# Differential attention beside an expert layer: second exponentials and projected output stay in PSUM, small sums of squares go to GpSimd

**Profiler page.** The page is one execution under the profiler, slowest core; times in us unless marked ns, Lnnn a source line. Parts: engine busy times, 40 slices in busy tenths (PEclk is TensorE's granted clock), DMA queues, the critical chain, the costliest instruction groups (busy, mean ns, idle before and its releaser), DMA issues.

```text
span 2738.5 us, 36455 instructions
## 1 busy us (share of the span) xinstructions
PE 2036.4 (74%) x8373; PEld 1153.2 (42%) x8514; DVE 2501.6 (91%) x10040; ACT 1626.9 (59%) x3349; POOL 1572.9 (57%) x918
## 2 busy tenths in 40 slices
PE   5676767777777777877777777787877777786755
PEld 2353434444444444434434444443434444344432
DVE  7966999999999999999999999999999999997775
ACT  3554655656666665656666665565656666574544
POOL 3733565665655656565665656566565665655255
PEclk8888989889889887989898898888989898898876
DMA  3000000000000000000000000000000000000000
GB/s 141 1 1 1 1 1 3 1 3 0 1 2 0 2 0 2 0 0 2 0 3 0 3 0 1 2 0 3 0 1 2 0 2 0 2 1 0 3 2 2
DMA packets 5671, 13.17 MB, mean 5 GB/s; under 512 B 1040, under 2 KB 4240, under 8 KB 4816
## 3 DMA queue, kind: packets, MB, share of 16 engines
q1 hardware_dynamic: 5520, 11.75, 1.2%
HBM read 9.65 MB, written 2.10 MB: 4 GB/s over the span
## 4 chain that ended last, share of the span: by engine, by line
DVE 61%; PE 19%; ACT 9%; issue 9%; POOL 1%; DVEq 0%; DMA 0%; POOLq 0%; SPq 0%; ACTq 0%
DVE w_buf L956 13%; DVE a_att L997 7%; DVE x_all L1010 6%; DVE rest L890 4%; DVE neg_max L985 3%; ACT e_buf L642 3%; DVE cands_a L915 3%; DVE top L894 2%; DVE cands_b L922 2%; PE s_ps L450 2%; DVE top L887 2%; DVE mix L993 2%; PE att_m L520 2%; PE s_ps L446 2%; PE att_m L544 2%
## 5 line engine op out<-in xcount | busy, mean ns | idle before, releaser
L813 POOL TENSOR_TENSOR p_acc<-p_acc,w_buf 128x1024 f32<-128x1024 f32 x448 | 1067.0, 2382 | 713.2 <-DVE w_buf L956 712.5
L642 ACT ACTIVATE e_buf<-s_ps,bias 128x1024 f32<-128x1024 f32 x512 | 572.7, 1119 | 313.1 <-PE s_ps L450 285.1
L956 DVE SCALAR_TENSOR_TENSOR w_buf<-s_ps,thr,e_buf 128x1024 f32<-128x1024 f32 x448 | 571.0, 1275 | 28.2 <-ACT e_buf L642 26.9
L446 PE MATMUL s_ps<-select_sb,high_midT 128*128 128x512 bf16 x883 | 313.1, 426 | 159.0 <-DVE w_buf L956 113.6
L450 PE MATMUL s_ps<-select_sb,lowT 64*128 64x512 bf16 x1024 | 343.4, 419 | 0.5 <-issue 0.4
L997 DVE SCALAR_TENSOR_TENSOR a_att<-e_att,mix 128x256 f32<-128x256 f32 x256 | 297.1, 1200 | 4.5
L781 POOL TENSOR_TENSOR out_scale<-mean_sq,minus_half 128x2 f32<-128x2 f32 x128 | 90.1, 704 | 342.3 <-DVE mean_sq L1003 342.1
L528 PE MATMUL att_s<-xlT,t_sb 128*128 128x256 f32 x1024 | 277.9, 419 | 6.9 <-ACT t_sb L694 4.0
L1010 DVE SCALAR_TENSOR_TENSOR x_all<-r_sb,out_scale,x_all 128x128 f32 (+1 forms) x256 | 255.2, 1037 | 4.1 <-POOL out_scale L781 2.3
L699 ACT ACTIVATE e_att<-att_s,neg_max 128x256 f32<-128x256 f32 x512 | 235.2, 478 | 33.3 <-DVE neg_max L985 33.3
L537 PE MATMUL att_m<-ident_sb,a_att 128*128 128x128 f32 x512 | 99.4, 326 | 185.7 <-DVE a_att L997 127.6
(11 more groups left out here) (100 smaller groups left out, 4102.9 us busy)
## 6 DMA issues: line engine op xcount, KB each, us to landing
out<-x_all SPq DMA_DIRECT2D x16, 128.0 KB, 1.8
x_all<-x SPq DMA_DIRECT2D x1, 1792.0 KB, 20.1
wqa_sb<-wq_a SPq DMA_DIRECT2D x1, 1024.0 KB, 7.7
wka_sb<-wk_a SPq DMA_DIRECT2D x1, 1024.0 KB, 9.7
wva_sb<-wv_a SPq DMA_DIRECT2D x1, 1024.0 KB, 11.7
woT_sb<-woT SPq DMA_DIRECT2D x1, 1024.0 KB, 13.7
wn_sb<-wvT SPq DMA_DIRECT2D x1, 1024.0 KB, 15.9
wq_sb<-wq SPq DMA_DIRECT2D x1, 512.0 KB, 4.8
```

The costliest lines, as they stand in the source:

```text
L446: mm(s_ps[:, h % 2, half], high_midT[:, n.odd(), h, :], select_sb[:, half], start=True, stop=False)
L642: go(e_buf[:, h % 2, :], s_ps[:, h % 2, :], ACT.Exp, bias=bias[:, n.odd(), h:h + 1]).then_inc(exp_done, 1)
L813: nc.gpsimd.tensor_tensor(p_acc[:, n.odd(), :], p_acc[:, n.odd(), :], w_buf[:, added.odd(), :], ALU.add).then_inc(head_added, 1)
L956: v.scalar_tensor_tensor(dst, s_ps[:, h % 2, :], thr[:, n.odd(), h:h + 1], e_buf[:, h % 2, :], ALU.is_ge, ALU.mult).then_inc(mask_done, 1)
```

**Starting point.**

- median of three runs: 2732.4 us
- span of the profiled execution: 2738.5 us
- TensorE matmul busy: 2036.4 us (74%)
- VectorE busy: 2501.6 us (91%)
- ScalarE busy: 1626.9 us (59%)
- GpSimd busy: 1572.9 us (57%)
- VectorE's share of the chain that ended last: 61%
- TensorE's share of that chain: 19%
- VectorE, mean_sq (L1003), 128 instructions: 21.0 us busy, 6.6 us idle before
- ScalarE, r_sb copy (L719), 128 instructions: 49.2 us busy
- GpSimd, out_scale (L781), 128 instructions of 128x2: 90.1 us busy

**Computes.**

```python
x = x + 0.5 * ffn(layernorm(x), ...)     # 8 heads, top-16 keys, 1024 experts in reach
x = x + attn(layernorm(x), ...)
x = x + 0.5 * ffn(layernorm(x), ...)

# attn, per batch and head (d_head 128, V 256 wide, 256 queries and keys):
A1 = Q1 @ K1.T * scaling ; A2 = Q2 @ K2.T * scaling
attn = softmax(A1) - lam * softmax(A2)
O = attn @ V
O = O / sqrt(mean(O * O) + EPS) * rms_scale * (1 - LAMBDA_INIT)
out += O @ Wo[head].T
```

**Modification.** The second exponential of each query tile is written back over its scores in PSUM instead of into SBUF, and VectorE combines it from there with the first one, which stays in SBUF. So the next head's scores wait for that combination instead of for the exponentials. The scalar factors for it are made by one tensor_scalar per query tile. The copy of the projected output from PSUM to SBUF by ScalarE is gone: VectorE adds it to x straight from PSUM, the projection moves from stage 8 to stage 9, and in its unit that addition stands ahead of the mask. yT gets a second buffer. The square of the first denominator and its addition to the mean square move from VectorE to GpSimd; EPS and the mean's divisor are folded into the scale of the Square and into the output weights.

```diff
-AFTER_MASK = (2, 4, 9)
+AFTER_MASK = (2, 4)
-PE_STAGES = ("normalize", 0, 1, 5, 6, 7, 8)
+PE_STAGES = ("normalize", 0, 1, 5, 6, 7, 9)
...
-        e_att = sb("e_att", [P, 4, 2 * P])
+        e_att = sb("e_att", [P, 2, 2 * P])
-        yT = sb("yT", [P, 2 * P])
+        yT = sb("yT", [P, 2, 2 * P])
... TensorE
                 elif stage == 1:
                     reach(pe, t_ready, a + 1)
-                    reach(pe, att_exp, a)
+                    reach(pe, a_ready, a)
...
-                elif stage == 8:
-                    att_m_free((r_ready, a + 1))
+                elif stage == 9:
+                    att_m_free((att_added, a + 1))
... ScalarE
                 elif stage == 3:
                     reach(act, neg_max_ready, a + 1)
-                    for c in range(4):
-                        q, b = c // 2, c % 2
-                        last = go(e_att[:, c, :], att_s[:, q, b * 256:(b + 1) * 256], ACT.Exp,
-                                  bias=neg_max[:, c:c + 1],
-                                  accum_out=z_att[:, q, b:b + 1])
+                    reach(act, z_sq_ready, a)
+                    for q in range(2):
+
+                        first_scores, second_scores = att_s[:, q, 0:256], att_s[:, q, 256:512]
+                        go(e_att[:, q, :], first_scores, ACT.Exp, bias=neg_max[:, 2 * q:2 * q + 1],
+                           accum_out=z_att[:, q, 0:1])
+                        last = go(second_scores, second_scores, ACT.Exp, bias=neg_max[:, 2 * q + 1:2 * q + 2],
+                                  accum_out=z_att[:, q, 1:2])
...
                         last = go(squares[:, q, :], att_m[:, q * 256:(q + 1) * 256], ACT.Square,
-                                  accum_out=sq_sum[:, q:q + 1])
+                                  scale=(2 * DIM_HEAD * EPS) ** -0.5, accum_out=sq_sum[:, q:q + 1])
...
-                elif stage == 8:
-                    reach(act, r_mm, a + 1)
-                    reach(act, att_added, a)
-                    go(r_sb[:, :, :].rearrange("p q d -> p (q d)"), att_m[:, 0:256], ACT.Copy).then_inc(r_ready, 1)
... GpSimd
+                elif stage == 4:
+                    reach(pool, att_exp, a + 1)
+                    nc.gpsimd.tensor_tensor(z_sq[:, h % 2, :], z_att[:, :, 0], z_att[:, :, 0],
+                                            ALU.mult).then_inc(z_sq_ready, 1)
                 elif stage == 8:
+                    reach(pool, sq_ready, a + 1)
+                    nc.gpsimd.tensor_tensor(mean_sq[:, :], sq_sum[:, :], z_sq[:, h % 2, :],
+                                            ALU.add).then_inc(mean_sq_ready, 1)
                     reach(pool, mean_sq_ready, a + 1)
+                    reach(pool, att_added, a)
                     inverse_root(out_scale[:, :], mean_sq[:, :]).then_inc(out_scale_ready, 1)
... VectorE
                     reach(dve, att_exp, a + 1)
-                    inverted = step(v.reciprocal(rz_att[:, :], z_att[:, :, 1]))
-                    v.scalar_tensor_tensor(eps_z[:, h % 2, :], z_att[:, :, 0], EPS, z_att[:, :, 0],
-                                           ALU.mult, ALU.mult)
-                    use(inverted)
-                    use(step(v.scalar_tensor_tensor(mix[:, :], z_att[:, :, 0], neg_lam[:, h:h + 1],
-                                                    rz_att[:, :], ALU.mult, ALU.mult)))
+                    use(step(v.reciprocal(rz_att[:, :], z_att[:, :, 1])))
+                    for q in range(2):
+                        mixed = step(v.tensor_scalar(mix[:, q:q + 1], z_att[:, q, 0:1], neg_lam[:, h:h + 1],
+                                                     rz_att[:, q:q + 1], ALU.mult, ALU.mult))
+                    use(mixed)
                     reach(dve, aT_mm, a)
                     for q in range(2):
-                        last = v.scalar_tensor_tensor(a_att[:, q, :], e_att[:, 2 * q + 1, :], mix[:, q:q + 1],
-                                                      e_att[:, 2 * q, :], ALU.mult, ALU.add)
+                        last = v.scalar_tensor_tensor(a_att[:, q, :], att_s[:, q, 256:512], mix[:, q:q + 1],
+                                                      e_att[:, q, :], ALU.mult, ALU.add)
                     last.then_inc(a_ready, 1)
-                elif stage == 8:
-                    reach(dve, sq_ready, a + 1)
-
-                    v.scalar_tensor_tensor(mean_sq[:, :], sq_sum[:, :], 1.0 / (2 * DIM_HEAD),
-                                           eps_z[:, h % 2, :], ALU.mult, ALU.add).then_inc(mean_sq_ready, 1)
                 elif stage == 9:
                     reach(dve, out_scale_ready, a + 1)
-                    reach(dve, r_ready, a + 1)
+                    reach(dve, r_mm, a + 1)
                     for q in range(2):
                         xt = x_rows(j * 2 + q)
-                        last = v.scalar_tensor_tensor(xt, r_sb[:, q, :], out_scale[:, q:q + 1], xt,
+                        last = v.scalar_tensor_tensor(xt, att_m[:, q * P:(q + 1) * P], out_scale[:, q:q + 1], xt,
                                                       ALU.mult, ALU.add)
```

More of the change, by code:

```diff
@@ L180, in build @@
         ascale = sb("ascale", [P, 2])
-        r_sb = sb("r_sb", [P, 2, P])
         xl = sb("xl", [P, 2, P])
@@ L185, in build @@
         neg_max = sb("neg_max", [P, 4])
-        e_att = sb("e_att", [P, 4, 2 * P])
+        e_att = sb("e_att", [P, 2, 2 * P])
         z_att = sb("z_att", [P, 2, 2])
         rz_att = sb("rz_att", [P, 2])
-        eps_z = sb("eps_z", [P, 2, 2])
+        z_sq = sb("z_sq", [P, 2, 2])
         mix = sb("mix", [P, 2])
@@ L275, in build @@
         r_mm = sem("r_mm")
-        r_ready = sem("r_ready")
         sq_ready = sem("sq_ready")
+        z_sq_ready = sem("z_sq_ready")
         mean_sq_ready = sem("mean_sq_ready")
@@ L510, in attention @@
                     reach(pe, xl_ready, Count(j, 1, 1))
-                    att_m_reader[0] = (r_ready, a)
+                    att_m_reader[0] = (att_added, a)
                     att_m_free((xlT_ready, Count(j, 1, 1)))
@@ L549, in attention @@
                     for q in range(2):
-                        last = mm(att_m[:, q * 256:(q + 1) * 256], yT[:, q * P:(q + 1) * P], wn_sb[:, h, 0:256],
-                                  start=True, stop=True)
+                        last = mm(att_m[:, q * 256:(q + 1) * 256], yT[:, h % 2, q * P:(q + 1) * P],
+                                  wn_sb[:, h, 0:256], start=True, stop=True)
                     last.then_inc(o_mm, 1)
-                elif stage == 8:
-                    att_m_free((r_ready, a + 1))
+                elif stage == 9:
+                    att_m_free((att_added, a + 1))
                     for q in range(2):
-                        last = mm(att_m[:, q * P:(q + 1) * P], yT[:, q * P:(q + 1) * P], wn_sb[:, h, 256:384],
-                                  start=True, stop=True)
+                        last = mm(att_m[:, q * P:(q + 1) * P], yT[:, h % 2, q * P:(q + 1) * P],
+                                  wn_sb[:, h, 256:384], start=True, stop=True)
                     last.then_inc(r_mm, 1)
@@ L707, in attention @@
                     reach(act, yT_mm, a + 1)
-                    go(yT[:, :], att_m[:, 0:256], ACT.Copy).then_inc(yT_ready, 1)
+                    reach(act, r_mm, a - 1)
+                    go(yT[:, h % 2, :], att_m[:, 0:256], ACT.Copy).then_inc(yT_ready, 1)
                 elif stage == 7:
@@ L1036, in attention_weights @@
                     wo_half = woT_sb[:, :, :].rearrange("p (h e) d -> p e h d", e=2)[:, e]
-                    last = v.tensor_scalar(wo_half, wo_half, rms_sb[:, e:e + 1], 1.0 - LAMBDA_INIT,
+                    last = v.tensor_scalar(wo_half, wo_half, rms_sb[:, e:e + 1], (1.0 - LAMBDA_INIT) * EPS ** -0.5,
                                            ALU.mult, ALU.mult)
```

**After the run.** Run time went up by 1.8%.

The changed kernel takes 2788.8 us (2774.3 to 2796.8) against 2734.4 us before: a ratio of 1.0185, 95% interval 1.0151 to 1.0219. It is slower by 1.5 to 2.2%, though VectorE's busy time fell by 351.6 us. Where less than 2% counts as the same, the interval lies on both sides of that line; it leaves no room for faster.

The account below looks back on a forecast made before the run. The prediction took VectorE, busy for 91% of the span, to bound the kernel. It took 475 us of savings from 2732 us and gave back some 120 us, for 2380 us, range 2280 to 2480.

Parts of the forecast that it names:

- VectorE waits for GpSimd, and a PSUM input ends that: Combination and additions to x: a PSUM input for each cuts 297 to 108 us and 255 to 72 us.
- 475 us less work on VectorE: VectorE's total saving: combination 189 us, additions to x 183, eps_z 46, mean_sq 21 and 7 of waiting, mix some 30.
- nearly all of it on the bounding engine: Of the saving of about 475 us, nearly all was said to fall on VectorE, though not all would reach the end.
- some 120 us given back: Allowance of some 120 us for TensorE's tightness, scores waiting for the combination, and SBUF-only instructions meeting GpSimd more often.
- TensorE becomes almost as tight as VectorE: TensorE, busy 2036 us, was to become almost as tight as VectorE, at about 2030 us.
- The way to the other side: Scores' wait and held bank stall TensorE 4 us per head, 128 heads; with GpSimd's instructions about 2750 us; slower: 0.02.

**Why the prediction failed.**

**Main cause of the slowdown.** The change puts two new waits into attention's loop, and the larger is the wait of a head's scores for the combination of the head before, which now reads the scores' PSUM banks. Put alone into the kernel before, that wait cost 330 us (2737.0 to 3067.3 us), where the combination takes 1263 ns a half and not 480. A kernel in which neither new wait exists (scores waiting for the exponentials only, the combination reading a constant PSUM bank, x added after the mask from an SBUF copy) takes 2502.8 us. It keeps the rest of the change, GpSimd's new instructions among it, so these are not what made the kernel slower. The four combinations:

| | addition to x from an SBUF copy | directly from PSUM |
|---|---|---|
| scores wait for the exponentials only | 2502.8 us | 2673.4 us |
| scores wait for the combination | 2778.5 us | 2788.8 us (the change) |

Alone, the wait of the scores costs 276 us, the direct addition 171 us; together 286 us. They are not additive: with either in place VectorE already stands idle for about 500 us (481.9 and 523.1 us, against 222.4 with neither), and the second then adds little. Against the 232 us that the rest of the change brings, 286 us leave it 54 us slower.

**Right: VectorE waits for GpSimd, and a PSUM input ends that.** The prediction read this from a combination of 2.46 us beside a GpSimd addition of 2.38 us. In the means, the combination fell from 1200 to 480 ns (423 was forecast), the addition to x from 1037 to 343 ns (281 forecast); busy time fell by 184.9 and 178.0 us, where 189 and 183 were forecast. The spread shows the cause more plainly than the means (shortest/median/longest in ns, behind the count; before, then after):

```profile
L997 DVE SCALAR_TENSOR_TENSOR a_att<-e_att,mix x256: 470/485/2660, 153.2 to 2627.3; 128x256 f32<-128x256 f32 x128
...
L1003 DVE SCALAR_TENSOR_TENSOR a_att<-att_s,mix,e_att x256: 473/480/485, 151.8 to 2668.4; 128x256 f32<-128x256 f32 x128
```

At least half of the combinations took no longer before than all of them do now: the 185 us saved were waiting, not work. In the timeline of before, a pair of them took 0.88 us with no GpSimd addition running beside it and another pair 4.95 us beside two such additions in a row. The Trainium skill, "SBUF — State Buffer", section "Who interferes with whom", says that a VectorE instruction with two SBUF inputs contends with a GpSimd instruction that reads SBUF, and one with a single SBUF input, outside its two-port modes, doesn't. These groups agree: 470 to 2660 ns with two SBUF inputs, 473 to 485 ns with one.

**Too high, but not decisive: 475 us less work on VectorE.** It was 351.6 us of busy time. mix (the scalar factors of the combination) saved 15 us instead of 30, and other instructions with SBUF inputs alone got dearer: best_d from 583 to 814 ns, scale from 437 to 628. The shortest best_d stayed at 0.27 us in both kernels; in the kernel before one took that with no GpSimd addition running and another 1.59 us beside one, so best_d, at least, met such an addition more often. The prediction named that effect and put it, together with all new waits, at 120 us.

**Wrong: "nearly all of it on the bounding engine", with some 120 us given back.** This is the step that failed. In the sum 2732 - 475 + 120 the 120 us stood for all new waits and for meeting GpSimd more often; in the two profiled executions that term came to 519 us, 123 of them saving that didn't come and 395.5 us more idle time of VectorE (236.9 to 632.4). The wait of the scores was seen, and was taken to bite only in units with little sorting. Before, the scores waited for the exponentials alone, 2.9 us in all. Now TensorE stood still 270.0 us in front of the scores, 111 times in 128 heads and up to 8.0 us, so not only where there is little sorting; and in TensorE's program the transposes of the map and the next unit's score sum, for whose exponentials a later mask waits, stand behind those scores, and so behind VectorE's combination. VectorE's share of the chain fell from 61 to 41%, TensorE's rose from 19 to 30%, ScalarE's from 9 to 13%.

**The direct addition** makes a second such turn. It stands ahead of the mask, waits for a projection made in the same unit, and the next product waits for it (102.3 us of TensorE's time); from there the chain goes through two products, two copies and the exponentials. Without the wait of the scores, it raised VectorE's idle time from 222.4 to 523.1 us: before the reciprocal of the denominators from 43.7 to 163.9 us, before the addition of the expert layer's output from 32.0 to 91.8, before the bias of the next tile's exponentials from 24.6 to 85.9. It saved 162 us of work there (239.0 to 77.1) and lost more. What in it costs this, the PSUM bank that is held, its place ahead of the mask or the product that now stands behind the score sum, isn't separated.

**Wrong: "TensorE becomes almost as tight as VectorE".** Its busy time of 2036 us was set beside VectorE's as if it were a bound. Without the two waits the kernel ran in a span of 2498.3 us with VectorE 91% busy and in 67% of the chain, TensorE in 15%. In the changed kernel no engine is busy for more than 77%: it was bound by the waits between engines, not by the load of one.

**The way to the other side was named and given hardly a chance.** The prediction put it as 4 us of stall on TensorE for each of 128 heads, together with GpSimd's new instructions, at about 2750 us (its own terms give 2732 - 475 + 512, about 2770); same and slower had a chance of 0.02 each. The two waits are what happened, but not in these parts: TensorE stood still for 372 us in front of them (270.0 and 102.3), 2.9 us a head, and GpSimd's new instructions had no share that the runs show. That 2788.8 us lies near 2750 is in part luck. What the rows gave for it wasn't worked through: which engines' work comes in line between one combination and the next.

**What stays open.** Moving the scores behind the unit's other work on TensorE, with the same wait, gave 2757.1 us, 32 us less; so the work of the same unit queued behind them explains only that part. The next unit's score sum was behind the scores in that run too. That the rest is the length of the loop itself is read from the chain, and wasn't isolated: how it splits between the wait, the slower clock behind it (below) and ScalarE's order isn't shown. The wait can't simply be dropped: without it the next head's scores could overwrite the second exponentials before they are combined. The Trainium skill, "PSUM — Partial Sum Buffer", section "PSUM bank collisions raise a hardware error", says that two engines on one bank and the same partitions at once raise an error. No run here shows that.

**What to carry to other kernels.**

A PSUM operand can free VectorE from waiting for GpSimd, but a PSUM bank that is read later is also free later: before moving an operand there, ask who writes that bank next, and follow that producer's work round to the reader. Where heads follow each other through one undoubled buffer, lengthening its hold turns overlapped engines into engines that take turns, and a busy time saved on the bounding engine comes back as idle time. A wait can be priced ahead by itself: one changed semaphore in the old kernel showed a loss of 330 us (more than the 276 us that it costs in the new one, as the old combination is longer), where some 120 us had been allowed for all new waits.

**What the runs showed of the hardware.**

```profile
1299.78 1.97 PE L527 MATMUL att_s<-xlT,t_sb 128*128 128x256 f32 x8 [2.42 <-DVE a_att L1003]
...
1308.05 1.56 PE L543 MATMUL att_m<-aT,xl 128*128 128x256 f32 x4 [2.45 <-DVE x_all L1011]
...
1299.78:1301.75 1.97, 1.97 (x11) 1.67 (x12) 1.97 (x24) 0.00 (x0) 1.97 (x3) 1.00 0.00 0
...
1310.18:1312.20 2.02, 2.02 (x5) 1.56 (x6) 2.02 (x14) 0.00 (x0) 1.42 (x1) 0.50 0.00 0
1316.42:1318.40 1.98, 1.98 (x10) 1.77 (x11) 1.98 (x21) 1.96 (x2) 1.71 (x3) 1.00 0.00 0
```

After 2.42 us of standing still the scores ran at 1.00; 2.45 us of it in front of the first product were followed by 0.50 in the second. So the length of one wait doesn't decide alone, and these rows don't show what else does. The mean clock of the whole run doesn't tell the loss: it was 0.856 before and 0.869 after. The Trainium skill, "TensorE: Matmul & The Clock Gate", section "Part 1: The HAM clock gate", has the two levels and an idle engine falling to the lower one. The trace agrees in the two stretches at 0.50, behind 5.11 and 2.45 us of standing still.
